# Metaformer on 8 cores: each core's two images worked one after the other, top and bottom halves on the partitions

### Which function is being tuned?

```
x = x + circ(ln_c(x))            # channel means over all pixels -> unit vector -> 4 outputs -> sigmoid scale s; circ = y * s
t = t + moe(ln_t(t))             # 8 experts 64->128->64, gelu, weights = softmax(gate), top 2 of 8 kept; all 8 are computed
x = x + conv4(ln_c(x))           # binarized 1x5 / 5x1 taps, dilation 1 and 2, 16 channels each
w = ln_t(t) @ wr + br            # layer 4: one routing weight per pixel
sel = top_k(w, 1568)[:1567]      # per image, of 3136 pixels; ties go to the lower index
t = t + scatter(sel, ffn(ln_t(t)[sel]) * w[sel])
```

### What was edited?

The partitions now hold 64 channels x 2 halves of one image (the bottom half in descending blocks of rows, so that both halves meet at the middle), and the free axis is image 0, then image 1. Each image has four chunks: 4+8+8+8 rows for image 0, 8+8+8+4 for image 1 (7 full chunks' worth of columns in 8 chunks). The layer 1 mean and scale, and the radix search, are done per image: `select`, `count`, `decide`, `hits`, `ranks`, `mask` exist once for each, and the search of one image passes over 128x448 instead of 128x896. The order is a list of stages with a PSUM bank written beside each, for all eight banks, instead of a timetable. The mask no longer holds the weight: `wspread` spreads the routing weight of a chunk on TensorE, `wread` copies it (ScalarE), GpSimd multiplies and adds it (`wmul`, `wadd`), and after the mask `mspread` spreads 0/1 flags by f16 matmuls and `pick` copies the chosen pixels over the residual. Six tiles (1,0) (1,2) (1,4) (1,6) (2,0) (2,1) of (layer, chunk) have the guess and Newton step, before (1,1) (1,3) (1,5) (2,0) (2,1).

```diff
-ROWS = 8
-T = ROWS * W
-CHUNKS = PIX // T
+HALVES = 2
+SIDE = PIX // HALVES
+QUARTERS = 4
+CHUNKS = IMG * QUARTERS
+ROWS_OF = (4, 8, 8, 8, 8, 8, 8, 4)
+SIDES = [range(0, 1), range(1, 4), range(4, 8)]
-GATES = [range(0, 1), range(1, 3), range(3, CHUNKS)]
...
+STAGES = """
+tc 1 0 @0; sq 1 0; vsum 1 0; tc 1 1 @1; guess 1 0; sq 1 1; tc 1 2 @2; newton 1 0; vsum 1 1; sq 1 2; mulT 1 0; tc 1 3 @3; tc
...
+2; tc 1 6 @1; guess 1 4; newton 1 4; evac 1 3; tc 1 7 @2; sq 1 6; cfold 0 @3; gcen @4; mulT 1 4; sq 1 7; back 1 4 @0; csq 0;
...
+select 0 6; select 1 0; count 0 6 @3; columns 1 @2; decide 0 6; count 1 0 @6; resid 6; decide 1 0; fup 4 0 @0; fup 4 1 @5;
+fup 5 1 @3; select 1 1; select 0 7; columns_read 1; count 1 1 @2; decide 1 1; columns 0 @7; fgelu 4 0; wspread 0 @0; fgelu 5
...
+6; count 1 6 @4; fgelu 6 1; decide 1 6; mspread 1 @5; wmul 1; mspread 2 @0; select 1 7; pick 2; mspread 0 @4; mspread 3 @6;
+out 2; count 1 7 @1; decide 1 7; hits 1; fdown 6 @2; pick 0; wread 5; pick 3; ranks 1 @7; wspread 6 @4; mask 1; wadd 1; wmul
+5; out 0; out 3; wadd 5; pick 1; ffn 6; mspread 5 @7; pick 5; mspread 4 @5; mspread 7 @6; pick 4; pick 7; out 1; out 5; out
+7; wread 6; wmul 6; out 4; wadd 6; mspread 6 @4; pick 6; out 6
+"""
...
+                elif name == "wmul":
+                    k, = piece
+                    done(pool, "fdown", k)
+                    done(pool, "wspread", k)
+                    pool.tensor_tensor(chunk(FT, k), chunk(FT, k), WB[:, slot(WB_RING, "wread", k), 0:COLS[k]],
+                                       ALU.mult).then_inc(s_wmul, 1)
+                elif name == "wadd":
+                    k, = piece
+                    pool.wait_ge(s_wmul, place("wmul", k) + 1)
                     pool.wait_ge(s_res4, place("resid", k) + 1)
+                    pool.tensor_tensor(chunk(FT, k), chunk(FT, k), chunk(X3, k), ALU.add).then_inc(s_out1, 1)
...
-                    pe.matmul(near, col["other"][0:IMG + 1, :], col["image"][0:IMG + 1, :], start=True, stop=False)
-                    pe.wait_ge(s_cnt, d + 1)
-                    pe.matmul(near, CNT[:, 0:1].to_broadcast([P, P]), col["pick"], start=False, stop=True).then_inc(s_full["N"], 1)
+                    pe.wait_ge(s_cnt[im], d + 1)
+                    fills(pe.matmul(bank(*stage)[:, 0:TRIES], CNT[:, im:im + 1].to_broadcast([P, P]), col["pick"], start=True, stop=True), *stage)
...
+                elif name == "wspread":
+                    for i, h in enumerate(HALF):
+                        one = col["route"][h, TRIES * i:TRIES * i + 1].to_broadcast([C, C])
+                        last = pe.matmul(wide(k, *stage)[h, :], one, chunk(XH4, k)[h, :], start=True, stop=True)
...
+                elif name == "mspread":
+                    for b in range(TILES[k]):
+                        for i, h in enumerate(HALF):
+                            last = pe.matmul(bank(*stage)[h, b * TL:(b + 1) * TL], own_column(i, k, b), ID16[:, :], start=True, stop=True)
...
-                    for j in range(TILES):
-                        last = pe.transpose(flat(*stage)[:, j * TL:(j + 1) * TL], MWB[:, slot(MWB_RING, "mask_wide", k), j, :],
-                                            ident[0:TL, 0:TL])
...
+                elif name == "pick":
+                    frees(dve.copy_predicated(chunk(X3, k), wide(k, "mspread", k).bitcast(I32), chunk(FT, k)), "mspread", k)
```

More of the change, by code:

```diff
@@ L19 @@
 PIX = H * W
-ROWS = 8
-T = ROWS * W
-CHUNKS = PIX // T
+HALVES = 2
+SIDE = PIX // HALVES
 TL = 112
-TILES = T // TL
-NT = PIX // TL
-TOK = TILES * IMG
+QUARTERS = 4
+CHUNKS = IMG * QUARTERS
+ROWS_OF = (4, 8, 8, 8, 8, 8, 8, 4)
+ROW_AT = (0, 4, 12, 20, 0, 8, 16, 24)
+COLS = [r * W for r in ROWS_OF]
+T = max(COLS)
+TILES = [n // TL for n in COLS]
+MAX_TILES = T // TL
+IMAGE = [k // QUARTERS for k in range(CHUNKS)]
+AT_COL = [IMAGE[k] * SIDE + ROW_AT[k] * W for k in range(CHUNKS)]
+FIRST = [a // TL for a in AT_COL]
+NT = IMG * SIDE // TL
+SMALL = [0, 7]
+BIG = [[1, 2, 3], [4, 5, 6]]
+TOK = MAX_TILES * HALVES
 E, HID = 8, 128
@@ L44 @@
 SQ_RING, NT_RING, G_RING, TMP_RING = 2, 3, 4, 3
-BCW_RING, MWB_RING = 2, 4
-POOL_ADDS = (0, 2, 4)
+BCW_RING, WB_RING = 2, 2
 SPREAD = 2
 GATE_ROWS = 32
-GATE_SIDE = P // GATE_ROWS
 IDLE_FIRST = 8
+SIDES = [range(0, 1), range(1, 4), range(4, 8)]
+SIDE_OF = {k: g for g, chunks in enumerate(SIDES) for k in chunks}
+SIDE_COLS = [max(COLS[k] for k in chunks) for chunks in SIDES]
+SHIFT = [SIDE_COLS[SIDE_OF[k]] // TL - TILES[k] for k in range(CHUNKS)]
 EARLY_COLS = dict(center=P, ident=P)
-LATE_COLS = dict(circ=16, norm=16, tri=TL, ones=TL, rank=E, tried=1, pick=IMG * TRIES, other=P, image=IMG * TRIES)
+LATE_COLS = dict(fold=P, circ=QOUT, all=P, tri=TL, ones=TL, rank=E, tried=1, pick=TRIES)
 WEIGHT_COLS = dict(gate=2 * E, gb=E, b1e=E, b2c=E, circ_w=P, up=E * HID)
-MORE_COLS = dict(w2e=E * C, conv=TAPS * 2 * 2 * CO, fup=F_HALVES * HID, fw2=F_HALVES * C, route=IMG * TRIES, fb1=F_HALVES, fb2=1, cb=1, br=1)
+MORE_COLS = dict(w2e=E * C, conv=TAPS * 2 * 2 * CO, fup=F_HALVES * HID, fw2=F_HALVES * C, route=HALVES * TRIES, fb1=F_HALVES, fb2=1, cb=1, br=1)
 def columns(sizes):
@@ L78, in const_tables @@
     p = np.arange(P)
-    img, ch = p // C, p % C
-    same = (img[:, None] == img[None, :]).astype(np.float32)
+    half, ch = p // C, p % C
+    same = (half[:, None] == half[None, :]).astype(np.float32)
     early = {"center": np.eye(P) - same / C, "ident": np.eye(P)}
     late = {
+        "fold": (ch[:, None] == ch[None, :]) * 1.0,
+        "all": np.ones((P, P)),
         "tri": (p[:, None] < np.arange(TL)[None, :]) * 1.0 - 1.0,
@@ L92, in const_tables @@
                 idx = np.where(idx >> (n - 1 - c) & 1 == 1, idx ^ 1 << (n - 1 - t), idx)
[L94 to L103, removed]
+    circ = np.zeros((P, QOUT))
+    for m in range(QOUT):
+        circ[:, m] = 1.0 - 2.0 * (idx[ch] >> (n - 1 - m % n) & 1)
@@ L104, in const_tables @@
+    late["circ"] = circ
+    tried = p % TRIES
     late["tried"] = np.maximum(tried, 1)
-    late["pick"] = (of[:, None] == column // TRIES) * (tried[:, None] == column % TRIES) * (tried[:, None] > 0) * 1.0
-    late["other"] = np.concatenate([(of[None, :] != np.arange(IMG)[:, None]) * -FAR, np.full((1, P), -FAR)])
-    late["image"] = np.concatenate([column[None, :] // TRIES == np.arange(IMG)[:, None], column[None, :] % TRIES == 0]) * 1.0
+    late["pick"] = (tried[:, None] == np.arange(TRIES)[None, :]) * (tried[:, None] > 0) * 1.0
@@ new lines @@
+down 0 2 @0; x1 5; down 0 0 @2; down 0 1 @1; gmax 1; store 0; back 2 1 @4; cast 0 1; x1 7; mulw 0 0; tc 2 7 @5; up 0 6 @2;
+acc 0 0; cast 0 3; evac 2 1; x1 6; x1 4; gfirst 1; sq 2 7; up 0 5 @6; mulw 0 1; tc 2 6 @4; gelu 0 5; gelu 0 6; gsecond 1; sq
+2 6; acc 0 1; mulw 0 2; acc 0 2; cast 0 2; up 0 4 @6; vsum 2 7; up 1 0 @2; down 0 3 @1; vsum 2 6; gelu 0 4; gboth 1; gexp 1;
+tc 2 5 @6; glog 2 @0; rstd 2 7; gelu 1 0; mulw 0 3; acc 0 3; sq 2 5; gsum 1; down 0 5 @1; gate 1; rstd 2 6; glog_rows 2;
+down 0 6 @7; down 0 4 @2; vsum 2 5; mulw 0 4; cw_rows 1 @3; mulT 2 7; cw_read 1; tc 2 4 @0; rstd 2 5; acc 0 4; mulw 0 5;
@@ new lines @@
+glog_turn 2 @3; store 1; glog_read 2; mulT 2 6; mulw 0 6; back 2 7 @5; sq 2 4; up 1 2 @1; vsum 2 4; gscale 6; mulT 2 5; up 0
+7 @3; down 1 0 @7; gscale 5; acc 0 5; evac 2 7; gelu 0 7; cast 1 0; prep_conv; up 1 1 @3; gelu 1 2; gelu 1 1; gelu_table 1;
+up 1 3 @5; up 2 1 @1; down 0 7 @3; down 1 1 @4; gelu 1 3; down 1 2 @5; mulw 0 7; acc 0 6; gelu 2 1; acc 0 7; mulw 1 0; rstd
+2 4; mulw 1 1; mulT 2 4; cast 1 1; up 1 4 @1; gelu 1 4; up 1 5 @6; cast 2 2; cast 1 2; gscale 4; up 2 0 @3; back 2 6 @1;
+gelu 1 5; acc 1 0; acc 1 1; cast 2 0; mulw 1 2; acc 1 2; back 2 4 @0; evac 2 6; gscale 7; tc 3 0 @2; evac 2 4; gmax 2; down
@@ new lines @@
+2; up 3 4 @5; gelu 3 2; mulw 2 3; gsum 2; up 3 3 @3; acc 2 2; cast 3 1; gate 2; up 3 1 @0; gelu 3 4; mulw 1 7; up 2 4 @5;
+down 3 2 @7; acc 2 3; gelu 3 1; down 3 0 @0; gelu 3 3; acc 1 7; mulw 3 0; gelu 2 4; down 3 4 @2; down 3 1 @1; back 2 5 @3;
+tc 3 1 @4; mulw 3 1; cast 3 3; cw_rows 2 @5; sq 3 1; acc 3 0; cw_read 2; mulw 3 2; evac 2 5; cast 3 2; up 3 6 @6; vsum 3 1;
+acc 3 1; rstd 3 1; up 3 5 @0; down 3 3 @3; down 2 4 @5; store 2; cast 5 0; mulw 3 3; gelu 3 6; down 3 6 @6; gelu 3 5; up 3 7
+@0; mulw 2 4; acc 3 2; gelu 3 7; acc 3 3; mulw 3 4; up 5 0 @2; gelu 5 0; mulT 3 1; up 2 5 @4; up 2 6 @0; acc 2 4; back 3 1
@@ new lines @@
+mulw 6 4; mulT 3 4; mulT 4 2; tanh_table; down 6 5 @3; acc 6 3; cast 6 3; down 6 7 @4; back 4 2 @7; back 3 4 @5; acc 6 4;
+fup 3 0 @0; mulw 6 5; low 3 5; evac 4 2; split 3 4; fgelu 3 0; mulw 6 6; acc 6 5; fup 2 0 @6; resid 2; acc 6 6; fgelu 2 0;
+fup 3 1 @2; resid 1; low 3 4; fgelu 3 1; mulw 6 7; rlog 0 0 @0; acc 6 7; conv 4 @1; back 3 7 @2; rlog_read 0 0; select 0 0;
+split 3 7; tc 3 6 @0; conv_read 4; count 0 0 @3; fdown 3 @1; sq 3 6; fup 2 1 @5; ffn 3; decide 0 0; low 3 7; fup 0 0 @1;
+fgelu 2 1; vsum 3 6; rstd 3 6; fgelu 0 0; fup 1 0 @3; resid 3; select 0 1; mulT 3 6; count 0 1 @7; tc 4 4 @5; back 3 6 @2;
@@ L416, in line @@
```

(224 more changed lines are left out.)

863 lines of the change are left out of this document (319 added, 544 removed), and 74 rows, old and new, of the table TIMETABLE.

### Where does the old version spend its time?

One profiled execution on the slowest core, in us unless ns is written; L12 is line 12 of the kernel. 1 busy time (PEld: TensorE's weight loads), 2 busy tenths in 40 slices (PEclk: granted clock), 3 DMA queues, 4 the chain that ended last, 5 costly groups with the idle time before them and its releaser, 6 DMA issues.

```text
span 237.8 us, 3765 instructions; the slowest of 8 cores (233.6 to 237.8 us)
## 1 busy us (share of the span) xinstructions
PE 209.1 (88%) x1239; PEld 100.2 (42%) x1239; DVE 146.0 (61%) x352; ACT 128.3 (54%) x187; POOL 116.9 (49%) x95
## 2 busy tenths in 40 slices
PE   7964888989999797899999999999999599999581
PEld 3943652434423322344343344342456433444270
DVE  1693879894655996246567454547549413757765
ACT  2572278976634971646646535578434355745160
POOL 6550022068677166573957796748626941000042
PEclk9995589999999999999999999999999979999955
DMA  6930000083997000899913620000000000000015
GB/s 145 287 111 4 0 0 1 5 214 100 148 247 157 0 0 19 190 225 255 206 59 77 156 80 0 0 0 4 0 3 3 0 0 0 0 3 0 1 68 204
DMA packets 10547, 17.66 MB, mean 74 GB/s; under 512 B 1200, under 2 KB 10272, under 8 KB 10528
## 3 DMA queue, kind: packets, MB, share of 16 engines
q1 hardware_dynamic: 10384, 17.29, 29.7%
q10 hardware_dynamic: 144, 0.13, 0.2%
HBM read 15.61 MB, written 1.81 MB: 73 GB/s over the span
## 4 chain that ended last, share of the span: by engine, by line
PE 61%; DVE 22%; DMA 5%; POOL 5%; issue 5%; ACT 1%; SPq 0%; DVEq 0%; ACTq 0%; POOLq 0%
PE up L945 19%; PE bank_O L954 15%; PE bank_T L868 6%; PE bank_O L1024 5%; PE bank_N L876 3%; PE bank_O L971 3%; DVE norm_tok L1122 3%; POOL rstd L692 3%; DMA weight_bcast<-cw_scratch 2%; DVE var_sum L1104 2%; DMA const_early<-early 2%; DVE weighted L1226 1%; PE bank_O L868 1%; PE bank_N L999 1%; POOL x L701 1%
## 5 line engine op out<-in xcount | busy, mean ns | idle before, releaser
L701 POOL TENSOR_TENSOR x<-x,weighted 128x448 f32<-128x448 f32 x56 | 63.7, 1139 | 35.0 <-DVE weighted L1226 30.8
L812 ACT ACTIVATE gelu<-up,w_first 128x896 f32<-128x896 f32 x56 | 54.6, 1003 | 39.1 <-PE up L945 24.0
L692 POOL TENSOR_TENSOR rstd<-var_sum,minus_half 112x8 f32<-112x8 f32 x23 | 37.6, 1640 | 40.2 <-DVE var_sum L1104 40.2
L945 PE MATMUL up<-norm,w_first 64*128 64x448 f32 x224 | 52.9, 573 | 2.4 <-ACT gelu L812 1.7
L954 PE MATMUL bank_O<-gelu,w_more 128*64 128x448 f32 x224 | 50.5, 555 | 2.6 <-DVE weighted L1226 1.2
L1226 DVE SCALAR_TENSOR_TENSOR weighted<-bank_O,w_first,weight_bcast 128x448 f32<-128x448 f32 x56 | 37.6, 681 | 21.3 <-PE bank_O L954 17.9
L1104 DVE TENSOR_REDUCE var_sum<-square 112x8 f32<-112x520 f32 x28 | 19.2, 693 | 22.5 <-ACT square L736 22.2
L945 PEld LDWEIGHTS up<-norm,w_first 64*128 64x128 f32 x224 | 18.5, 185 | 26.0 <-issue 23.6
L954 PEld LDWEIGHTS bank_O<-gelu,w_more 128*64 128x64 f32 x224 | 12.8, 135 | 32.9 <-issue 32.4
L712 POOL TENSOR_TENSOR x<-x,x_in 128x448 f32<-128x448 f32 x3 | 4.0, 1338 | 33.1 <-DVE x_in L1312 33.1
L868 PE MATMUL bank_T<-const_early,x 128*112 128x128 f32 x120 | 17.6, 292 | 2.7 <-DVE x L1155 2.6
(11 more groups left out here) (162 smaller groups left out, 227.9 us busy)
## 6 DMA issues: line engine op xcount, KB each, us to landing
weight_bcast<-cw_scratch SPq DMA_DIRECT2D x54, 224.0 KB, 6.5
x_in<-x SPq DMA_DIRECT2D x7, 224.0 KB, 6.0
out<-x SPq DMA_DIRECT2D x7, 224.0 KB, 2.1
w_more<-more SPq DMA_DIRECT2D x1, 626.5 KB, 10.2
w_first<-weights SPq DMA_DIRECT2D x1, 596.0 KB, 9.2
const_late<-late SPq DMA_DIRECT2D x1, 228.5 KB, 7.5
const_early<-early ACTq DMA_DIRECT2D x1, 128.0 KB, 3.9
cw_scratch<-cw_rows SPq DMA_DIRECT2D x1, 112.0 KB, 2.2
```

The source lines that it names most:

```text
L692: pool.tensor_tensor(RS[:, layer - 1, k, :], VS[:, layer - 1, k, :], HALF_NEG[0:TL, :], ALU.pow).then_inc(s_rs, 1)
L701: pool.tensor_tensor(chunk(X2, k), chunk(X2 if e else X1, k), TMP[:, slot(TMP_RING, "mulw", k, e), :], ALU.add).then_inc(s_acc, 1)
L812: act.activation(G[:, n % G_RING, :, :], Z[BANK[stage]][:, :, 0:T], func, bias=bias[:, e:e + 1]).then_inc(s_free[BANK[stage]], 1)
L945: last = pe.matmul(Z[BANK[stage]][:, i, 0:T], w[h, e, :], src[h, k * T:(k + 1) * T], start=True, stop=True)
```

### How fast was the old version?

| | us |
|---|---|
| time, median of 3 runs | 238.49 (238.2 to 238.72) |
| span of the profiled execution, slowest core | 237.8 (cores 233.6 to 237.8) |
| PE busy | 209.1 (88%), 1239 instructions |
| VectorE (DVE) busy | 146.0 (61%), 352 instructions |
| ScalarE (ACT) busy | 128.3 (54%), 187 instructions |
| GpSimd (POOL) busy | 116.9 (49%), 95 instructions |
| chain that ended last | PE 61%; DVE 22%; DMA 5%; POOL 5%; issue 5% |

### What did the forecast say?

TensorE, nearly full, sets the time from about 40 to 222 us, chains of short VectorE steps ahead of and behind it. Sum: 238.5 - 6 - 8 + 5 = 229.5 us, range 222 to 237.

### Did it help?

The kernel after the change took 280.9 us (median of 4) against 238.6 for the kernel before beside it: ratio 1.178, 95% interval 1.171 to 1.184. The change made it slower by 42 us. In some executions the cores of one die show a lower granted clock and take some per cent longer; the ratios, and the time of about 283 us further down, are taken from executions without this.

The account below looks back on a forecast made before the run.

Parts of the forecast that it names:

- the scale of image 0 needs 3.5 chunks' worth of data instead of 7: At the front: experts start earlier while image 1's norms run beneath them, taking back 6 of 10.4 idle us of TensorE.
- from the last digit to the end it takes about 8 us instead of 16: At the end: weights are applied beforehand, a chunk needs only flags, one copy and its store; 8 us back.
- Image 0 is finished under the search of image 1: At the end: image 0's work is done during image 1's search, part of the 8 us expected back there.
- About 6 us more on TensorE where it is full, 5 in the sum: In the full middle stretch: spreading weights, near 0.95 us for each of 7 full chunks, less dropped work, adds about 6 us.
- strongest other side: Rival in the full stretch: digit rounds' waits for VectorE eat the 14 us gained, ending at 243; chance of slower 0.15.
- half of 1.15: In the search: a pass over 448 columns should take about half of 1147 ns.
- -6 + 5 - 8: The forecast's terms: 6 us back at the front, 5 more on full TensorE, 8 back at the end.

### Why was the prediction wrong?

The prediction was 229.5 us (range 222 to 237, faster at 0.82); the kernel took 280.9 us against 238.6. "Cured" below means the kernel after the change with every image load and store issued as two DMAs, one for each half of the partitions; it took 236.4 us. Point by point:

- **The main cause was in no term of the sum: loads and stores were taken to cost what they did before, without a reason.** I read the changed patterns as a change of address only. The change makes one DMA carry both halves of an image, so its pattern in memory begins with a dimension of 2 that can't be merged with the 64 channels behind it. Loads and stores then ran at a DMA share of 0.13 (2/16) and 44 to 51 GB/s, where the kernel before had shares up to 0.92 and 245 GB/s. With each image DMA split in two, each beginning with 64 channels, the kernel took 236.4 us; with two DMAs that each begin with 2 again, about 283. The split of the loads alone gave 260.7, of the stores alone 257.6, so 20 and 23 us less than 280.9. The Trainium skill, DMA: Bandwidth & Descriptors, section "Why a DMA increments its semaphore by 16 and not by 1", says that the slowest dimension of both patterns that isn't 1 sets the engine count, the largest number up to 16 that divides both. By that rule 2 and 128 give 2, and the trace agrees with a share of 0.13.
- **That the scale of image 0 needs 3.5 chunks' worth of data instead of 7, so that experts start earlier (6 us back).** The step assumed that chunks come as fast as before. They came every 4.5 us, and the first expert matmul started at 55.1 us instead of 34.4. Cured, it started at 32.7, a gain of 1.7 us. Two things in the traces show why it isn't 6. The loads are only a part of the front: in the kernel before all 7 chunks had landed at 10.7 us and the first `x1` started at 23.6; cured, the chunks of image 0 have landed at 9.4 us and the first `x1` starts at 22.6. And in the static order TensorE reaches `cfold 0`, the first step of image 0's scale, only behind the transposes of all eight chunks (`tc 1 7; sq 1 6; cfold 0`). So the scale waits for image 1 as well: cured, `cfold 0` starts at 16.7 us, 7.3 us after image 0's data; with the slow loads at 39.4 us, right behind chunk 7 at 38.4, though image 0's last chunk was transposed at 20.9. What another order would give was not run.
- **That from the last digit to the end it takes about 8 us instead of 16.** In the kernel as changed, 29.6 us passed after VectorE's last instruction alone. Cured, the last digit is decided at 221.2 and the span ends at 233.6: 12.4 us, where the kernel before has 15.2 (222.6 to 237.8). That is a gain of 2.8, not 8. "Image 0 is finished under the search of image 1" did not happen: the mask of image 0 is there at 215.4 us, but the first pick of any chunk ends at 220.7, half a us before the last digit, so all 16 stores fall at the end. They are issued by SyncE one behind the other, 0.6 us each, from 220.7 to 231.4:

```profile
220.70 10.69 SPq L493 DMA_DIRECT2D out<-x  x16
```

  The last pick ends at 228.6 us, but its two stores are issued at 230.2 and 230.8, as SyncE is still at the others; the last one lands 2.3 us later. So 5.0 us pass behind the last pick, where the kernel before with its 7 stores has 2.6. Part of what the split gives is thus taken back by twice as many issues. The path of the last chunk's weights makes the last pick late besides. It runs from the down matmuls (L860) over the spreading of the weights (L871), their copy (L670), the multiply (L531) and the add (shown as L273) on GpSimd to the pick (L1136); start and length in us:

```profile
219.36 0.37 PE bank L844 x2
219.73 3.13 PE bank L860 x8
...
223.73 0.92 PE bank L871 x4
...
224.68 0.64 ACT route_bcast L670
...
225.46 1.13 POOL x_in L531
...
226.63 1.17 POOLq L273
...
227.89 0.66 DVE x L1136
```

  Those down matmuls took 3.13 us at a granted clock of 0.50 from 220 to 223 us (the level of 1.2 GHz), where 8 such matmuls took 1.65 us at 1.00 in the kernel before; TensorE had been busy 7.78 of the 10 us ahead of it. This delay costs little at the end: on core 5 the clock stayed at 1.00 there and the last pick ended 6.4 us after the last digit instead of 7.4, yet the span still ended 11.9 us after it, as the 16 stores took 10.1 us to issue there too.
- **About 6 us more on TensorE where it is full, 5 in the sum.** Too much. TensorE is busy 208.7 us in the cured kernel and 209.1 before. The new work (weights 6.6, flags 2.2, counts 5.7 us) stands against mask transposes of 6.7 and counts of 6.5 that are gone. Between the first expert matmul and the last digit 188.5 us pass on the slowest core, before 188.2; over the eight cores it is 183.3 to 188.8 against 185.4 to 188.6.
- **The strongest other side, 16 digit rounds that make TensorE wait about 0.8 us each, 243 us**, did not happen. Ahead of the count matmuls of the cured kernel TensorE waited 2.3 us in all for VectorE's pass over the tried digits. A pass took 0.68 us, though, and not half of 1.15, so the 16 passes together cost 10.9 us where 8 cost 9.2.
- **The guess and Newton tiles** had no term. With GpSimd powers in the place of all six, the cured kernel took 243.3 us, some 7 us more and slower than the kernel before (239.2 beside it), and the first expert matmul started 4.7 us later, as GpSimd worked off powers of 1.6 us one after the other. This is what all six are worth together. The kernel before had five such tiles already, so it is not what the change of tiles gave; that was not run.

Summed for the spans of the slowest cores, cured against before: -1.7 + 0.3 - 2.8 = -4.2 us, where I had -6 + 5 - 8. The slowest core is also one of those with less clock: the cores of the cured kernel end between 226.7 us (mean granted clock 0.972) and 233.6 (0.941), those of the kernel before between 233.6 (0.955) and 237.8 (0.938).

### What carries over to other kernels?

When a change regroups what lies on the partitions, read the pattern of every load and store as the DMA gets it: if it begins with a small dimension that can't be merged with the next, split the DMA along that dimension. A DMA share that sits at a small fraction such as 2/16 while nothing else runs is the sign. Count the issues too, as 16 stores at 0.6 us each on one queue outlasted the last pick here. And count the last piece's whole path to its store, not only the step that was made shorter. Where one static order runs on every engine, look up in it what stands ahead of the step that is to start earlier; that its data are there is not enough.

### What was not expected of the hardware?

- A load or store whose pattern begins with a 2 that can't be merged ran at 44 to 51 GB/s and a DMA share of 0.12 to 0.13, for the 1.6 MB of stores 37 us; split along that dimension the loads reached 196 GB/s and 0.95. In the kernel before, a 2 x 64 pattern written over equal steps ran at 209 GB/s and 0.79, and the kernel at its old time (ratio 0.999). Whether the tools or the chip merge the two dimensions, no run here shows.
- Issuing such DMAs holds up the queue behind them. SyncE's load instructions in the kernel after (duration min/median/max in ns), and in the one with all loads and stores split:

```profile
L463 SPq DMA_DIRECT2D x_in<-x x8: 526/2200/5432, 0.7 to 22.4; - x8
```

```profile
L468 SPq DMA_DIRECT2D x_in<-x x16: 466/596/602, 0.7 to 10.8; - x16
```

  Twice as many DMAs are all issued by 11.4 us, where the eight whole ones took until 25.9; the load of the first weights stands behind them on this queue and was issued at 11.4 and 25.9.
